# ScalarE instead of VectorE applies scale and shift to the turned LayerNorm

**Profiler page.** One profiled execution on the slowest core, in us unless ns is written; L12 is line 12 of the kernel. 1 busy time (PEld: TensorE's weight loads), 2 busy tenths in 40 slices (PEclk: granted clock), 3 DMA queues, 4 the chain that ended last, 5 costly groups with the idle time before them and its releaser, 6 DMA issues.

```text
span 2845.8 us, 71711 instructions
## 1 busy us (share of the span) xinstructions
PE 2411.3 (85%) x22617; PEld 1826.0 (64%) x22617; DVE 2205.9 (78%) x5896; ACT 1649.8 (58%) x5029; POOL 1524.3 (54%) x1932
## 2 busy tenths in 40 slices
PE   3698888888888988979889798898888888888987
PEld 2466666676666856657566676666666676666856
DVE  7786787868787686877878678786787868787686
ACT  3783547736486364853658446684457835477364
POOL 2683338824486244852459434683347823487244
PEclk6899989999999999999999999999999999999999
DMA  6100100001000110001000010000100001000100
GB/s 245 60 5 9 50 5 14 5 16 42 5 14 5 31 28 13 6 9 31 24 17 5 5 37 19 17 5 5 48 7 17 5 12 46 5 14 5 31 28 9
DMA packets 60843, 68.08 MB, mean 24 GB/s; under 512 B 6505, under 2 KB 53226, under 8 KB 60043
## 3 DMA queue, kind: packets, MB, share of 16 engines
q1 hardware_dynamic: 60430, 63.07, 7.2%
HBM read 46.20 MB, written 16.85 MB: 22 GB/s over the span
## 4 chain that ended last, share of the span: by engine, by line
PE 41%; DVE 24%; issue 15%; ACT 8%; POOL 8%; DVEq 1%; POOLq 0%; ACTq 0%
PE banks L742 11%; PE banks L744 10%; PE banks L743 10%; ACT arena L1151 3%; DVE small L1518 3%; POOL arena L1313 3%; POOL arena L1297 2%; DVE arena L1414 2%; DVE arena L1401 2%; PE banks L999 2%; DVE arena L1412 2%; DVE arena L1446 2%; ACT arena L1168 1%; DVE hf L1390 1%; PE banks L756 1%
## 5 line engine op out<-in xcount | busy, mean ns | idle before, releaser
L1355 POOL TENSOR_TENSOR farena<-farena 128x256 f16<-128x256 f32 x352 | 240.0, 685 | 517.6 <-ACT farena L1242 517.6
L1346 POOL TENSOR_TENSOR arena<-arena 128x1024 f16<-128x1024 f32 x128 | 273.7, 2138 | 308.7 <-ACT arena L1184 308.6
L742 PE MATMUL banks<-hth,whi 128*128 128x256 f16 x1536 | 430.0, 280 | 0.1
L743 PE MATMUL banks<-htl,whi 128*128 128x256 f16 x1536 | 430.0, 280 | 0.0
L744 PE MATMUL banks<-hth,wlo 128*128 128x256 f16 x1536 | 429.3, 279 | 0.0
L1297 POOL TENSOR_SCALAR arena<-arena,small 128x128 f32<-128x128 f32 (+1 forms) x516 | 389.9, 767 | 72.2 <-DVE small L1441 72.2
L1233 ACT ACTIVATE farena<-banks 128x256 f32<-128x256 f32 x352 | 134.6, 383 | 373.0 <-PE banks L744 318.8
L1168 ACT ACTIVATE arena<-arena,small 128x128 f32<-128x128 f32 (+1 forms) x516 | 286.3, 583 | 0.0
L1177 ACT ACTIVATE arena<-banks 128x1536 f32<-128x1536 f32 x128 | 185.6, 1450 | 168.3 <-PE banks L1007 167.9
L1313 POOL TENSOR_TENSOR arena<-arena 128x384 f32<-128x384 f32 x262 | 272.1, 1038 | 19.9 <-DVE arena L1414 19.5
L742 PE MATMUL banks<-whi,hth 128*128 128x512 f16 (+2 forms) x652 | 224.8, 351 | 29.4 <-PEq L593 29.4
(11 more groups left out here) (225 smaller groups left out, 7998.3 us busy)
## 6 DMA issues: line engine op xcount, KB each, us to landing
arena<-in_wall_dram SPq DMA_DIRECT2D x16, 730.0 KB, 6.3
gate<-gates_dram SPq DMA_DIRECT2D x32, 256.0 KB, 3.4
stacks<-vl SPq DMA_DIRECT2D x48, 128.0 KB, 3.1
qst<-stacks SPq DMA_DIRECT2D x128, 48.0 KB
kst<-stacks SPq DMA_DIRECT2D x128, 48.0 KB
xin<-in_x_dram SPq DMA_DIRECT2D x18, 256.0 KB, 2.7
stacks<-q1h SPq DMA_DIRECT2D x32, 128.0 KB, 2.4
out_dram<-xs SPq DMA_DIRECT2D x16, 256.0 KB, 2.7
```

The source lines that it names most:

```text
L742: nc.tensor.matmul(dst, lhs[0], rhs[0], start=start, stop=False, skip_group_check=skip)
L743: nc.tensor.matmul(dst, lhs[0], rhs[1], start=False, stop=False, skip_group_check=skip)
L1346: nc.gpsimd.tensor_tensor(p1l[:, y, 0:1024], p1[:, y, 0:1024], p1h[:, y, 0:1024], ALU.subtract).then_inc(lo_pool.handle, 1)
L1355: nc.gpsimd.tensor_tensor(fl[:, z, :], fa[:, (n - 1) % 3, :], fh[:, z, :], ALU.subtract)\
```

**Starting point.**

- median of 3 runs: 2846.38 us (2840.21 to 2851.3)
- profiled execution: 2848.65 us, span 2845.8 us
- TensorE matmul (PE): 2411.3 us busy, 85%
- VectorE (DVE): 2205.9 us busy, 78%
- ScalarE (ACT): 1649.8 us busy, 58%
- GpSimd (POOL): 1524.3 us busy, 54%

**Computes.**

```python
h = _layernorm(x, axis=-1) * (1 + ca) + sa
x = x + ga * _L0_attn_ref(h, ...)
h = _layernorm(x, axis=-1) * (1 + cb) + sb
x = x + gb * _L0_ffn_ref(h, ...)
...
h = _layernorm(x, axis=-1) * (1 + ca) + sa
x = x + ga * _L1_attn_ref(h, ...)
h = _layernorm(x, axis=-1) * (1 + cb) + sb
x = x + gb * _L1_ffn_ref(h, ...)
```

**Patch.** The two operations that apply scale and shift move, for all 64 `lnc` items in the loop, from VectorE's list to ScalarE's, as `activation` with the function Identity, a bias and a scale by partition. They stand there directly ahead of the copy to f16. The tile `hf`, its f32 contents, the PSUM bank and the semaphores stay. VectorE keeps `lnd`. The set-up LayerNorm ahead of the loop is untouched.

```diff
@@ ScalarE, stage(item) @@
                     elif kind == "lnc":
                         k, s = item[1:]
+                        wait(misc_mm, MISC[item])
+                        for c in range(DC):
+                            a = 4 * k + c
+                            ins = nc.scalar.activation(hf[:, c * T:(c + 1) * T], misc[:, c * T:(c + 1) * T],
+                                                       ACT.Identity, bias=mcol[:, s, a + 2:a + 3],
+                                                       scale=mcol[:, s, a:a + 1])
+                        ins.then_inc(misc_free.handle, 1)
                         wait(misc_free, MISC[item])
                         nc.scalar.activation(hth[:, s].rearrange("p c n -> p (c n)"), hf[:, :],
                                              ACT.Copy).then_inc(h_hi.handle, 1)
@@ VectorE, stage(item) @@
-                    elif kind == "lnc":
-                        k, s = item[1:]
-                        wait(misc_mm, MISC[item])
-                        for c in range(DC):
-                            a = 4 * k + c
-                            ins = nc.vector.tensor_scalar(hf[:, c * T:(c + 1) * T], misc[:, c * T:(c + 1) * T],
-                                                          mcol[:, s, a:a + 1], mcol[:, s, a + 2:a + 3],
-                                                          ALU.mult, ALU.add)
-                        ins.then_inc(misc_free.handle, 1)
                     elif kind == "lnd":
```

**After the run.** Change in run time: +0.49%.

The kernel with the change takes 2863.82 us (median of 7 runs, 2858.22 to 2867.34) against 2847.72 us before (7 runs, 2839.97 to 2855.67): a ratio of 1.0049, 95% interval 1.0034 to 1.0064. It is slower by half a per cent, 14 us by the ratio. The profiled execution has a span of 2864.8 us, 19.0 us more than before.

A forecast was written before the change was run, and what follows sets the result against it. The prediction held that no one engine bounds the kernel throughout, with VectorE in the pacing ring of the second attention and TensorE nearly full in the feed-forwards. Savings of 14 + 2 + 2 = 18 us gave 2846 - 18 = 2828 us, range 2810 to 2842.

The forecast's parts named there:

- a kernel slower by over 0.5%: Whole kernel: chance 0.05, against 0.62 for faster by over 0.5% and 0.33 for within 0.5%.
- the term for the second attention: Second attention: ScalarE works in idle time, VectorE reaches the small addition 1.0 us earlier; 0.9 us at 16 places, 14 us.
- the two reads: ScalarE's two new PSUM reads per LayerNorm: about 0.75 us for both, estimated from the tanh's 383 ns.
- The first attention: New 0.75 us fills ScalarE's idle 0.71 us, most gain is lost; 0.15 us saved at 16 places, 2 us.
- GpSimd's rope would start some 0.7 us earlier: First attention: GpSimd's rope alone starts some 0.7 us earlier, while VectorE's next work waits for ScalarE's copy.
- the way to a slower kernel that the prediction had named: First attention: reads take 0.6 us each, ScalarE without slack delays every step by 0.5 us; part of about 2854 us.
- The feed-forwards: Feed-forwards: TensorE is nearly full, so 32 places at 0.05 us give 2 us saved.
- another wait that takes the place of VectorE's: Second attention: another wait replaces VectorE's; with first-attention delays of 0.5 us a step, ends at about 2854 us.

**Why the prediction was wrong.**

The prediction gave 2828 us, a gain of 18 us: 14 us in the second attention, 2 in the first, 2 in the feed-forwards, and it held a kernel slower by over 0.5% for the least likely outcome. The measured time was 2863.8 us, a ratio of 1.0049 (1.0034 to 1.0064), so the kernel became slower by just under 0.5% where a gain of 0.6% was forecast.

**The main cause.** In the second attention, once in each pass, VectorE's low half of a LayerNorm (a subtraction of two SBUF tiles) is issued 0.15 us after GpSimd has begun its 128x1024 subtraction, and this meeting holds it until GpSimd is done: it takes 2.53 us instead of 0.69. Before the change it was issued 0.92 us ahead of GpSimd. The delay moves VectorE's next small write fully into GpSimd's next subtraction (1.75 us; before the change it met only the end of it and took 0.64 us), TensorE idles for 4.46 us instead of 1.54, and the interval between two exponentials grows from 5.63 to 8.73 us. In the profiled execution the second attention is 2.18 us longer in the mean of the 8 passes, 17.4 of the 19.0 us by which the span grew. Four runs bear it out. With that one LayerNorm's scale and shift back on VectorE and the other seven of a pass on ScalarE, the kernel took 2840.0 us. With GpSimd's subtraction there cut to 64 of 1024 columns VectorE's low half took at most 0.70 us, and the kernel 2823.4 us. With the low half merely placed behind two reductions of PSUM, nothing left out, it took 2821.1 us. And with only that one LayerNorm moved, the meeting with GpSimd ahead took place in 2 of 8 passes of one execution: there the interval was 8.73 us, in the other 6 it was 4.28 to 4.47 us.

**The step that failed** is the term for the second attention, "I expect 0.9 us saved at each of 16 places, 14 us": in the profiled execution the stage lost 17.4 us. One half of the step held: ScalarE worked in what had been 3.24 us of idle time, and VectorE reached the small addition, for which TensorE waits, sooner. At the first of the two places of a pass the gain was 0.99 us, at the second 0.78 us up to the meeting. The other half, that this gain reaches the end of the stage, did not hold at the second place, where the meeting cost 3.10 us. What was missing is the question what an earlier ScalarE sets off. Its copy of the probabilities releases GpSimd, GpSimd came 1.1 us earlier against VectorE (0.92 us behind it before, 0.15 us ahead of it after), and its instruction shares something with VectorE's. The rows to see this were in the trace before: VectorE's subtraction of the mean beside a subtraction of GpSimd, and GpSimd's next one with "5.61 <-ACT" in brackets, which said that it would move with ScalarE:

```profile
718.61 2.54 DVE L1635 TENSOR_SCALAR xn<-xs,small 128x256 f32<-128x256 f32 x2
...
718.85 2.15 POOL L1346 TENSOR_TENSOR arena<-arena 128x1024 f16<-128x1024 f32 x1 [1.36 <-ACT arena L1184]
...
726.62 2.13 POOL L1346 TENSOR_TENSOR arena<-arena 128x1024 f16<-128x1024 f32 x1 [5.61 <-ACT arena L1184]
```

VectorE's two instructions took 2.54 us together, against 1.08 us at three of the four places in the feed-forwards and 0.74 us at their shortest, in the first attention. In the kernel before this happened at all 16 places in the second attention, the second instruction ending 0.15 us after GpSimd each time. So VectorE was being held by GpSimd already before the change.

**ScalarE's price.** I sized the two reads at 0.75 us together, from the tanh's 383 ns. Back to back they took 1.02 us, 563 ns each (median), at the place shown in the second attention. The tanh has constants for scale and bias; these have a value per partition for both. The Trainium skill, on the page "ScalarE: Activation LUTs", section "What ACT_TABLE_LOAD costs", puts an activation with immediate scale and bias at 186 ns + 0.833 ns a column and each operand of one value per partition at about 93 ns more. The trace agrees: 563 - 383 = 180 ns for two of them. An estimate by that page's figures is 186 + 213 + 186 = 585 ns for each of these reads.

**The first attention.** I expected 0.15 us gained at each of 16 places, with ScalarE just filling its slack of 0.71 us. It overran the slack by 0.3 us, and each such step became 0.22 us longer (8.92 to 9.14), 3.5 us in all instead of 2 us gained. Here too the low half meets GpSimd, whose rope addition now starts ahead of it: 1.02 us instead of 0.67, at all 16 places. The prediction had said that GpSimd's rope would start some 0.7 us earlier, and did not ask what it would run into. How much of the 0.22 us comes from ScalarE's work and how much from this meeting no run separates. This is the way to a slower kernel that the prediction had named (reads of 0.6 us each), at under half of its price (0.22 us a step instead of 0.5), and it isn't the main thing that made the kernel slower.

**The feed-forwards.** The forecast of 2 us gained was near: 0.53 us x 8 = 4.2 us by the tanh intervals of the first one, nothing in the second, which TensorE fills. That the small sum came out near is luck: it was not 0.05 us at each of 32 places.

**The other side.** Among the ways to a slower kernel the prediction named another wait that takes the place of VectorE's in the second attention, and put the end at about 2854 us. That was the right thing to look for, but the wait was left without a name or a row, and the kernel came out 10 us slower still.

**What to carry to other kernels.**

Freeing one engine moves the start of all that it releases. Before moving work, follow that release one engine further, and lay the earlier start beside what runs there: an instruction of GpSimd and one of VectorE with two SBUF inputs should not meet where VectorE is on the path (the subtraction of the mean, with one SBUF tile and two columns by partition, was held in the same way). A margin of 0.2 us between two starts in different engines is not a margin: with the meeting the change lost 14 us, and with the low half placed behind the two reductions it gained 25. When a kernel gets worse though each step looks better, look for an untouched instruction that became longer: waits of this kind are hidden in durations, and the minimum, median and maximum of a group show them at once.

**What the runs showed of the hardware.**

A VectorE subtraction of two SBUF tiles that is issued while a GpSimd subtraction runs lasts until 0.55 us after GpSimd's end (2.53 us instead of 0.69), and a write of 8 columns is held too, until 0.05 us after it (1.75 us instead of 0.19). Issued 0.11 us ahead of GpSimd it takes its 0.68 us, and GpSimd's becomes longer, 2.57 us instead of 2.13. Reductions of a PSUM bank run beside GpSimd in 0.69 and 1.22 us. The Trainium skill describes this on the page "SBUF — State Buffer", section "Who interferes with whom": a VectorE instruction with two SBUF inputs contends with a GpSimd instruction that reads SBUF, the pair of ports is an exclusive lock, and the order of issue decides who blocks. The trace agrees in each of the three points.

VectorE's subtraction of the mean (TENSOR_SCALAR, one SBUF tile of 128x256 f32 and a column by partition for each of its two scalars) is held as well: 2.2 us instead of 0.4 for one instruction. At under 0.1 us between the two starts the trace doesn't tell who waits: with VectorE 0.08 us ahead it took 0.41 us (and GpSimd 2.32 us), with VectorE 0.06 us ahead it took 2.34 us.

The granted clock of TensorE can go with the order of two other engines. In the kernel with one LayerNorm moved GpSimd came first in the two passes with a clock of 1.00 ahead of the meeting, and VectorE in the six with about 0.7, and the slower TensorE went with the faster step, 4.3 us instead of 8.73. That the clock is the cause is read from the order of the rows and not shown by a run; with all LayerNorms moved and GpSimd's subtraction cut short, VectorE came first also in a pass with a clock of 1.00 in the 3 us ahead of that exponential.
